# Band matrices held and loaded per channel in place of per pair of channels, in the depthwise convolution of a two-layer network

## The diff under test

A record and an entry of the ring hold one channel in place of two. The stride at which a weight matrix is read goes from 36 to 18 bytes. The ring has 8 entries in place of 4, in the same space. A channel's entry is loaded by four DMAs with rows of 612 bytes; before, a pair's entry was loaded by four DMAs with rows of 1224 bytes. TensorE signals after each channel, and the waits on that signal count channels. The reordering of the taps into pairs in `band_tables` (two DMAs) falls away.

```diff
-UNITS = C // 2
-MATS = 2 * TAPS
 BLOCK = 32
-STRIP = (BLOCK + 2) * MATS
-RECORD = 20480
+STRIP = (BLOCK + 2) * TAPS
+RECORD = 10240
+RING = 8
...
-                for h in range(2):
-                    sp.dma_start(unit_rows.rearrange("u (d h m) -> u d h m", d=3, h=2)[:, :, h, :],
-                                 tap_rows.rearrange("(u h) (d m) -> u h d m", h=2, d=3)[:, h, :, :],
-                                 allow_slow_non_contiguous=True).then_inc(spread, 16)
-                sp.wait_ge(spread, 48)
...
-        band = sb("cv_band", [128, 4, W + 2, MATS], F16)
+        band = sb("cv_band", [128, RING, W + 2, TAPS], F16)
...
-        conv = Flow(sem("cv_conv"), UNITS)
+        conv = Flow(sem("cv_conv"), C)
...
-                def load_band(i, unit):
-                    until(sp, conv, i, unit + 1 - 4)
+                def load_band(i, c):
+                    until(sp, conv, i, c + 1 - RING)
                     settle(sp)
                     for block in range(128 // BLOCK):
                         rows, first = slice(BLOCK * block, BLOCK * block + BLOCK), BLOCK * block
-                        sp.dma_start(band[rows, unit % 4, first:first + BLOCK + 2, :].rearrange("r q m -> r (q m)"),
-                                     k.bands[unit, 0:BLOCK * STRIP].rearrange("(r e) -> r e", r=BLOCK)).then_inc(band_in[unit % 4], 16)
+                        sp.dma_start(band[rows, c % RING, first:first + BLOCK + 2, :].rearrange("r q m -> r (q m)"),
+                                     k.bands[c, 0:BLOCK * STRIP].rearrange("(r e) -> r e", r=BLOCK)).then_inc(band_in[c % RING], 16)
...
-                            for half in range(2):
-                                load_band(now[0], 2 * now[2] + half)
+                            for n in range(4):
+                                load_band(now[0], 4 * now[2] + n)
...
-                        unit, bank = 2 * u + half, ps[:, u % 4, :]
-                        pe.wait_ge(band_in[unit % 4], i * (64 * UNITS // 4) + 64 * (unit // 4 + 1))
-                        for n in range(2):
-                            c = 2 * half + n
+                        bank = ps[:, u % 4, :]
+                        for c in (2 * half, 2 * half + 1):
+                            at_c = 4 * u + c
+                            pe.wait_ge(band_in[at_c % RING], i * (64 * C // RING) + 64 * (at_c // RING + 1))
...
-                                    weights = band[:, unit % 4, 1:1 + W, TAPS * n + 3 * kind + dy]
+                                    weights = band[:, at_c % RING, 1:1 + W, 3 * kind + dy]
...
-                        last.then_inc(conv.sem, 1)
+                            last.then_inc(conv.sem, 1)
```

More of the change, by code:

```diff
@@ L1501, in sb @@
             return scope.enter_context(nc.sbuf_tensor(name, shape, dt))
-        zero = sb("bd_zero", [UNITS, RECORD // FILLS], F16)
+        zero = sb("bd_zero", [C, RECORD // FILLS], F16)
         taps = sb("bd_taps", [128, TAPS])
@@ L1528, in band_tables @@
         tap_rows = nc.dram_tensor("tap_rows", (C, 3 * TAPS), F16, kind="Internal").ap()
-        unit_rows = nc.dram_tensor("unit_rows", (UNITS, 3 * MATS), F16, kind="Internal").ap()
         with nc.Block() as block:
@@ L1599, in _ @@
                 sp.wait_ge(spread, 16)
-                for h in range(2):
-                    sp.dma_start(unit_rows.rearrange("u (d h m) -> u d h m", d=3, h=2)[:, :, h, :],
-                                 tap_rows.rearrange("(u h) (d m) -> u h d m", h=2, d=3)[:, h, :, :],
-                                 allow_slow_non_contiguous=True).then_inc(spread, 16)
-                sp.wait_ge(spread, 48)
                 sp.wait_ge(zeroed, 16 * FILLS)
-                shifted = k.bands[:, 0:BLOCK * (STRIP + MATS)].rearrange("u (r e) -> r u e", r=BLOCK)
-                sp.dma_start(shifted[:, :, 0:3 * MATS], unit_rows.rearrange("(a u) e -> a u e", a=1)
-                             .broadcast_to([BLOCK, UNITS, 3 * MATS]), allow_slow_non_contiguous=True).then_inc(k.banded, 16)
+                shifted = k.bands[:, 0:BLOCK * (STRIP + TAPS)].rearrange("c (r e) -> r c e", r=BLOCK)
+                sp.dma_start(shifted[:, :, 0:3 * TAPS], tap_rows.rearrange("(a c) e -> a c e", a=1)
+                             .broadcast_to([BLOCK, C, 3 * TAPS]), allow_slow_non_contiguous=True).then_inc(k.banded, 16)
 PAIRS = 16
@@ L1663, in convolve @@
         stored = [sem(f"cv_stored{n}") for n in range(PAIRS)]
-        band_in = [sem(f"cv_band_in{n}") for n in range(4)]
+        band_in = [sem(f"cv_band_in{n}") for n in range(RING)]
         made = Flow(sem("cv_made"), 2 * CHUNKS)
@@ L1800, in split @@
                         until(act, made, b, 2 * u + 2)
-                        until(act, conv, b, 2 * (u + 1 - 4))
+                        until(act, conv, b, 4 * (u + 1 - 4))
                         nc.scalar.activation(parts[:, u % 4, 0, :, :], norm[:, u % 2, :, :], ACT.Copy, scale=4096.0)
@@ L1883, in add @@
                     def add(b, q, u):
-                        until(dve, conv, b, 2 * u + 2)
+                        until(dve, conv, b, 4 * u + 4)
                         for n in range(4):
@@ L1939, in remainder @@
                         until(dve, high, b, u + 1)
-                        until(dve, conv, b, 2 * (u + 1 - 4))
+                        until(dve, conv, b, 4 * (u + 1 - 4))
                         v.scalar_tensor_tensor(parts[:, u % 4, 1, :, :], norm[:, u % 2, :, :], 4096.0, parts[:, u % 4, 0, :, :],
@@ L2197, in program @@
             prepare(nc, sem, p, k)
-            k.bands = nc.dram_tensor("bands", (UNITS, RECORD), F16, kind="Internal").ap()
+            k.bands = nc.dram_tensor("bands", (C, RECORD), F16, kind="Internal").ap()
             k.banded = sem("banded")
```

## The computation

```python
def _L1_conv_ref(x, weight, alpha_x, alpha_w):
    xq = ste_sign(x, alpha_x)          # sign(x) in the forward pass
    wq = ste_sign(weight, alpha_w)
    out = dwconv(xq, weight, channels) + dwconv(x, wq, channels)   # 3x3, one filter per channel
    return out
...
x = x + _L1_conv_ref(_ln_c(x), L1_conv_weight, L1_conv_alpha_x, L1_conv_alpha_w)
t = _to_tokens(x)
t = t + _L1_ffn_ref(_ln_t(t), ...)
```

## Where the time went without the edit

| what | kernel before |
|---|---|
| median of 3 runs | 9106.06 us |
| profiled execution | 9102.06 us, span 9100.4 us |
| TensorE busy | 7663.7 us (84%) |
| VectorE busy | 7032.3 us (77%) |
| ScalarE busy | 5163.7 us (57%) |
| GpSimd busy | 6251.2 us (69%) |
| loads of `cv_band` | 4096 DMAs of 38.2 KB, 2.0 us from issue to landing |
| first and last of these issues | 5105.3 us and 7828.5 us from the start |
| DMA queue q1 (SyncE's) | 678864 packets, 771.03 MB, 29.6% of 16 engines |

### One profiled run, no edit

How to read it: one execution, slowest core, us unless ns; L and a number is a source line. 1 busy time by engine, 2 the same in 40 slices (tenths; PEclk the granted TensorE clock), 3 DMA queues, 4 the chain that set the end, 5 groups by cost and what they waited for, 6 DMA issues and landing times. The chain is left out here.

```text
span 9100.4 us, 229634 instructions
## 1 busy us (share of the span) xinstructions
PE 7663.7 (84%) x63679; PEld 6903.2 (76%) x63679; DVE 7032.3 (77%) x20413; ACT 5163.7 (57%) x14482; POOL 6251.2 (69%) x9104
## 2 busy tenths in 40 slices
PE   7999999989999999899839688888888888668676
PEld 6888888888888888888827577777777777457444
DVE  7999999989989999899842688888888888723222
ACT  4666666678888888888800145545545545401222
POOL 5777777768878887788830578878878878522444
PEclk9999999999999999999955899999999999856666
DMA  2222222223333333333324456656656656333999
GB/s 83 74 74 74 72 71 73 74 69 107 105 103 105 107 103 103 103 103 103 92 62 122 122 148 170 163 146 169 164 144 169 166 140 159 81 101 92 395 401 384
DMA packets 1036609, 1204.82 MB, mean 132 GB/s; under 512 B 127056, under 2 KB 850640, under 8 KB 1002832
## 3 DMA queue, kind: packets, MB, share of 16 engines
q1 hardware_dynamic: 678864, 771.03, 29.6%
q10 hardware_dynamic: 307840, 274.24, 10.4%
q0 software_dynamic: 49152, 151.18, 4.3%
HBM read 777.92 MB, written 417.11 MB: 131 GB/s over the span
## 5 line engine op out<-in xcount | busy, mean ns | idle before, releaser
L1753 PE MATMUL ps_conv<-cv_parts,cv_band 128*128 128x127 f16 (+1 forms) x12288 | 1626.7, 232 | 243.1 <-DMA cv_band<-bands 99.1
L1753 PEld LDWEIGHTS ps_conv<-cv_parts,cv_band 128*128 128x128 bf16 x12288 | 1342.0, 149 | 405.3 <-issue 235.5
L1753 PE MATMUL ps_conv<-cv_signs,cv_band 128*128 128x127 f16 (+1 forms) x12288 | 1619.3, 231 | 0.0
L1753 PEld LDWEIGHTS ps_conv<-cv_signs,cv_band 128*128 128x128 f16 x12288 | 1316.2, 149 | 0.0
L2002 POOL TENSOR_TENSOR cv_norm<-cv_x,cv_mean 128x512 f32<-128x512 f32 x512 | 807.5, 1577 | 419.2 <-DVE cv_parts L1941 352.4
L1887 DVE SCALAR_TENSOR_TENSOR cv_x<-ps_conv,unscale,cv_x 128x128 f32<-128x128 f32 x2048 | 797.6, 457 | 333.0 <-PE ps_conv L1753 319.7
L848 PE MATMUL ps_queries<-ctx,qa_qt 128*128 (+1 forms) x4096 | 831.2, 348 | 194.7 <-ACT qa_qt L903 108.1
L848 PEld LDWEIGHTS ps_queries<-ctx,qa_qt 128*128 128x128 f32 x4096 | 679.0, 195 | 298.6 <-issue 137.4
L889 ACT ACTIVATE qa_qp<-qa_qb,qa_bias,qa_sc 128x128 f32<-128x128 f32 x2048 | 842.0, 491 | 1.3 <-POOL qa_bias L983 1.3
L248 PE MATMUL ps_keys<-wk,ka_x 128*128 128x192 f32 x4096 | 842.0, 329 | 0.0
L309 ACT ACTIVATE ka_kp<-ka_kb,ka_bias,ka_sc 128x128 f32<-128x128 f32 x2048 | 841.5, 485 | 0.0
(11 more groups left out here) (303 smaller groups left out, 20739.1 us busy)
## 6 DMA issues: line engine op xcount, KB each, us to landing
cv_band<-bands SPq DMA_DIRECT2D x4096, 38.2 KB, 2.0
x_wide<-qa_x SPq DMA_DIRECT2D x512, 260.0 KB, 3.9
cv_x<-x_wide ACTq DMA_DIRECT2D x256, 520.0 KB, 4.3
ka_x<-in_x SPq DMA_DIRECT2D x128, 1024.0 KB, 4.8
qa_x<-in_x SPq DMA_DIRECT2D x128, 1024.0 KB, 7.1
x_rows<-cv_x ACTq DMA_DIRECT2D x256, 512.0 KB, 4.1
tc_x<-x_rows SPq DMA_DIRECT2D x512, 256.0 KB, 9.0
out<-tc_o POOLq DMA_DIRECT2D x512, 256.0 KB, 6.1
```

The source lines that it names most:

```text
L1753: last = nc.tensor.matmul(out[:, to], weights.bitcast(BF16) if kind == 0 else weights, moving, start=dy == 1 and step == 0, stop=dy == 2 a ...
```

## Measured

The kernel now needs 17.7% more time.

| what | before | after |
|---|---|---|
| median | 9108.15 us (4 runs, 9101.49 to 9118.79) | 10718.68 us (4 runs, 10707.92 to 10726.98) |
| span of the profiled execution | 9100.4 us | 10725.4 us |
| first to last issue of `cv_band` | 5105.3 to 7828.5: 2723 us | 5121.5 to 9454.8: 4333 us |
| from the last of them to the end | 1272 us | 1271 us |

The ratio of the times is 1.1766, with a 95% interval of 1.1746 to 1.1787: the kernel became 1610 us slower. Of the 1625 us between the two spans, 1610 lie in the convolution stage.

A forecast was written before the change was run, and what follows sets the result against it. The prediction took SyncE's issuing of band loads to bound the convolution stage: 1127 us more for 8192 issues, lowered to 1070 us, on top of the 9108.15 us before, gave 10180 us, with 8 in 10 between 9800 and 10480.

The forecast's parts named there:

- That SyncE would become the limit: Convolution stage: sixteen issues at 0.47 us need 7.5 us a chunk against 5.32, so TensorE waits for bands in every chunk.
- That an issue costs the same whatever it moves: SyncE's band loads: halving the piece saves little; taps load 0.34 us, 512 KB store 0.44, band load 0.42 median.
- That the stride, the finer release and the shorter preparation lie off the path: Weight loads at 18 bytes, finer release and two DMAs less don't set the time; the DMAs save a few microseconds at most.
- The stage as 8192 x 0.47 = 3850 us: Convolution stage: 8192 band-load issues on SyncE at 0.47 us each take 3850 us, 1127 us more than before.
- The price of 0.47 us: SyncE's time per band-load issue, read as 0.46 to 0.49 us where nothing holds it.
- The 57 us taken off: Convolution stage: the added 1127 us lowered to 1070, as some issues may be nearer to the shortest, 0.30 us.
- The 1070 us predicted: Convolution stage: the growth finally forecast, 1127 us of added issuing with a little taken off.
- The way to the other side: SyncE's issues follow piece size: at 0.30 us, sixteen take 4.9 us a chunk, 5.32 stays the limit, kernel about 9090 us.

## Looking back

### Why the prediction was right about the path and wrong about the size

**That SyncE would become the limit: right.** The prediction said that 16 issues a chunk need more than the 5.3 us that a chunk took, so that TensorE would wait for bands in every chunk. SyncE's waits for a free entry of the ring fell from 413.5 us to 0.4 us and TensorE's for bands rose from 87.5 to 801.3 us between 5200 and 7900 us. This is the main cause of the 1610 us lost: twice as many DMAs to issue, on an engine that issues one in 0.529 us in the mean, so that 8192 of them take 4333 us where the stage took 2723. It is shown from both sides. The kernel before with each band load split in two, at the old sizes, took 10693.57 us; the changed kernel with one DMA for two channels, at the new sizes, took 9112.91 us, 1.0002 times the time before.

**That an issue costs the same whatever it moves: right for the band loads.** It took 421 ns in the median for 32 pieces of 1224 bytes, 421 for 32 of 612, 420 for 16 of 1224, and 427 for 64 of 612. It isn't one price for every DMA. Of SyncE's other DMAs in the kernel before, a load of 1024 KB took 0.33 us and one of 2 KB 0.63 us, by its tile views:

```profile
L225 SPq DMA_DIRECT2D ka_x<-in_x x128: 332/333/1593, 45.2 to 1836.6; - x128
...
L1084 SPq DMA_DIRECT2D e_sums<-total x8: 625/632/634, 4587.0 to 7931.6; - x8
```

So the bytes don't set it, but the kind of DMA does; what in the kind does so wasn't tried.

**That the stride, the finer release and the shorter preparation lie off the path: right.** The stride, the signal per channel and the shorter preparation are still there in the variant that takes the time before. The finer release, which that variant doesn't use, had nothing to give: in the changed kernel SyncE waited for a free entry for 0.4 us in all.

**The stage as 8192 x 0.47 = 3850 us: the term that failed.** The kernel was forecast at 10180 us and took 10718.68, since the stage took 4333 us. The price of 0.47 us came from three short stretches in which nothing hindered an issue, and it was right for those: the unhindered mean is 0.467 us. But the mean over the stage is 0.529 us, since 478 issues of the changed kernel last over 0.7 us, up to 2.4. The four loads of a band take 302, 421, 421 and 421 ns when unhindered; over that, all issues together carry 452 us more. These and 8192 x 0.467 = 3826 us make 4278 of the 4333; the other 55 lie in the gaps between issues.

The prediction put these long issues at nothing, without a reason, though its own rows left room for them: before the change 4096 x 0.47 = 1925 us of issues and 413.5 us of waiting make 2339 us, and the stage was 2723 us long. Of the 385 us that this leaves, 30 are waiting before 5200 us (over the whole stage SyncE waited 443 us), and the trace has 344 as time over the unhindered 302 and 421 ns; 401 issues lasted over 0.7 us, and the row with the median beside it had the longest, 2609 ns. The loss is as large as it is because SyncE's slack is used up: now every long issue is paid in full.

Two things come together with the long issues. Cutting the image's stores to an eighth took the 452 us down to 269, and as much, 183 us, off the stage. Of the 269, 210 lie in issues beside a burst of the instruction queue; that the bursts lengthen these issues is not shown.

**The 57 us taken off "as issues after a wait or with smaller pieces may be nearer to the shortest": nothing came off.** The shortest, 302 ns, belongs to the first of the four issues that load one band, before the change and after, and not to small pieces, and the 0.47 us of a mean issue already held it. The 1070 us predicted, these 57 and the 483 between 3850 and 4333 make the 1610 us by which the stage grew.

**The way to the other side, an issue time that follows the size of the pieces, with a kernel at about 9090 us: refuted** by the medians above, 421 ns for pieces of 1224 and of 612 bytes.

### What to carry to other kernels

Count the DMAs that one engine has to issue in a step of the loop, times the mean distance between them, and hold that against the step's time, as for any other engine, although the page of the profile does not count issuing as busy. Take the mean over a long stretch, not the median or a clean burst: (stretch less its waits) / issues was (2723 - 443) / 4096 = 0.56 us here before the change. The new 0.529 us came out between that and the 0.47 us of a clean burst, since the number of issues doubled while the time lost in long ones only grew from 344 to 452 us. When a layout is to be made finer, keep the number of DMAs by letting one of them carry several of the finer pieces: with one DMA for two channels the finer layout took 9112.91 us in place of 10718.68.

### What the runs showed of the hardware

- The time to issue one of these band loads on SyncE hardly depended on its bytes or its number of pieces: 420 to 427 ns for 16 to 64 pieces and 19.1 to 38.2 KB. The first of a group, right after the instruction that waits for a free entry and an increment of a semaphore, took 302 ns, but the gap before it is longer (177 ns and not 42), so that a group of four takes 1.87 us. In the kernel before with each load split in two, where a group has eight issues, only the first of the eight was short.
- Issues last 1 to 2.4 us now and then, nearly always beside other traffic: 374 of the 378 over 1 us in the changed kernel overlap with an image DMA on its way or come with a burst of the instruction queue. It made hardly a difference who issued that traffic (4333 us of stage with the image's DMAs from ScalarE, 4292 from GpSimd); how much it was did (4150 us with 117 MB of stores less).
- Clearing the ring took VectorE 3958 ns before and 7858 ns after, for the same bytes: its record has 4680 elements of uint32 per partition before and 9360 of f16 after. The Trainium skill has the rule, under "VectorE: DVE Perf Modes", section "Zero memsets can be issued as uint32 (trn2)": one cycle per element whatever the type, so zeroes are best written as 4-byte words. The two durations agree in that an element costs the same, 0.85 and 0.84 ns. The variant with one DMA for two channels paid these 3.9 us as well and ended at the time before.
